# The two ends of a fused attention and mixture-of-experts kernel are recut

### What is the reference?

```python
def layer(x):                                  # x: 4 x 1024 x 256, float32
    q, k, v = (x @ w + b for w, b in ...)      # 16 heads of 128
    logits = einsum(q, k) / sqrt(128) - 1e10 * (1 - causal_mask)
    x = layernorm(x + softmax(logits) @ v @ w_o + b_o)
    shared = (silu(x @ Ws_gate) * (x @ Ws_up)) @ Ws_down        # hidden 352
    scores = softmax(x @ W_router)                              # 8 experts
    top 2 of the scores are the combine weights
    routed = sum over experts of combine * ((silu(x @ We_gate[e]) * (x @ We_up[e])) @ We_down[e])   # hidden 176
    return layernorm(x + routed + shared)
```

### Which lines change?

The last unit gets a step list of its own, without the query and key projections of a next unit. The turning of the first shared tile, the splitting of the shared gate and up weights (into the space of xT, which is free by then) and the statistics of the last batch are put into the last unit and TAIL. The output bias is added to a batch when it is loaded rather than when it is normalized. Pad rows are made once at the start of the kernel, in the space of a probability buffer: one copy goes to a DRAM tensor, pad_rows, another to the end of x_disp, and ScalarE waits for both before its first unit; the feed-forward part then copies pads from DRAM to DRAM. Five shared tiles stand ahead of the loop (EARLY = 5), ranking comes after the second third of the second tile, the rows are sent before expert weight pieces 6, 5 and 4 are converted, and the first tile behind the loop is turned within its last step. The diff is cut to its core.

```diff
+    before = steps
+    if final:
+        steps = [dict(s) for s in steps if not (s["kind"] in ("q", "k") and s["head"] == 2)]
+        for k, s in enumerate(s for s in steps if "full" in s):
+            s["full"] = k
+
     last = {}
-    for lap in range(2):
-        for s in steps:
+    for lap, taken in enumerate((before, steps)):
+        for s in taken:
             if "frees" in s:
...
+    def set_pads(self, pool, pads, trash, k):
+
+        columns = pads[:, :, self.D + 1:self.D + 2]
+        if k == 0:
+            pool.memset(pads, 0.0).then_inc(self.pads_set, 1)
+            pool.wait_ge(self.pads_set, 1)
+        else:
+            pool.wait_ge(self.pads_kept, 16)
+        pool.iota(columns, [[P, self.E], [1, 1]], self.PAD_TARGET + trash * self.E * P, 1,
+                  allow_small_or_imprecise_dtypes=True).then_inc(self.pads_set, 1)
+
     def add_bias(self, pool, b, k):
     def add_stats(self, dve, b, k):
-        self.wait(dve, "a_sum", b, k + 1)
+
         for i in range(2 * k, 2 * k + 2):
...
     FIRST_STEPS, _ = attention_schedule(first=True)
+    FINAL_STEPS, _ = attention_schedule(final=True)
+    MISSED = len([s for s in STEPS if "full" in s]) - len([s for s in FINAL_STEPS if "full" in s])
     ROUTE_STEPS = [attention_schedule(route=k)[0] for k in (1, 2, 3)]
-    TAIL = [s for s in STEPS if s["kind"] in ("turn", "pv") and s["unit"] == 0]
-    TAIL += [dict(s, full=k, bank=k, banks=1, free={"exp_done": 0, "proj_low_done": 0, "output_added": 0})
+    released = {"exp_done": 0, "proj_low_done": -MISSED, "output_added": 0}
+    TAIL = [dict(kind="front", c=c, bank=c, banks=1, free=released) for c in range(DC)]
+    TAIL += [s for s in STEPS if s["kind"] in ("turn", "pv") and s["unit"] == 0]
+    TAIL += [dict(s, full=k - MISSED, bank=k, banks=1, free=dict(released, **({"tok_low": k + 1} if k < DC else {})))
              for k, s in enumerate(s for s in STEPS if s["kind"] == "o")]
     TAIL = [dict(s, place=k) for k, s in enumerate(TAIL)]
+    TAIL += [dict(kind="stats", k=s["j"], place=s["place"] + 2.25) for s in TAIL if s["kind"] == "o"]
+    TAIL += [dict(kind="moments", place=len(TAIL) + 2.5)]
...
                             loads(b * PAIRS + g, g, (g + 1) % PAIRS)
+                        load_stream(b + 1)
                         loads(b * PAIRS + PAIRS, 0, 1)
-                        load_stream(b + 1)
                         with sp.Fori(1, ROUTES + 1) as g:
+                    load_stream(0)
                     loads(0, 0, 1)
-                    load_stream(0)
+                    sp.wait_ge(rt.pads_set, 2)
+                    sp.dma_start(rt.pad_rows.rearrange("(e p) d -> p e d", p=P), pads).then_inc(rt.pads_kept, 16)
+                    sp.wait_ge(rt.pads_set, 3)
+                    sp.dma_start(rt.x_disp[rt.E * rt.REGION:, :].rearrange("(e p) d -> p e d", p=P), pads).then_inc(rt.pads_kept, 16)
                     with sp.Fori(1, ROUTES + 1) as g:
...
                     rest_of_batch(B - 2)
-                    with sp.Fori(ROUTES + 1, PAIRS) as g:
-                        loads(g + (B - 1) * PAIRS, g, (g + 1) % PAIRS)
+                    with sp.Fori(ROUTES + 1, PAIRS - 1) as g:
+                        loads(g + (B - 1) * PAIRS, g, g + 1)
+                    load_o(B * PAIRS - 1, PAIRS - 1)
...
                                 made.then_inc(pv_done, 1)
+                            elif kind == "front":
+                                if s["c"] == 0:
+                                    pe.wait_ge(rt.sems["a_back"], rt.per["a_back"])
+                                for i in range(rt.TT):
+                                    made = pe.transpose(slot[:, i * P:(i + 1) * P], stream[:, i, s["c"] * P:(s["c"] + 1) * P], ident[:])
+                                made.then_inc(rt.turned, 1)
                             elif kind == "row":
...
                     run(0, BEFORE, 0)
+                    act.wait_ge(rt.pads_kept, 2 * 16)
                     run(0, FIRST_STEPS)
...
                             run(b * PAIRS + PAIRS + 1 + k, ROUTE_STEPS[k], route=b)
-                    with act.Fori(ROUTES + 1, PAIRS) as g:
+                    with act.Fori(ROUTES + 1, PAIRS - 1) as g:
                         run(g + (B - 1) * PAIRS, STEPS)
-                    run(B * PAIRS, TAIL)
+                    run(B * PAIRS - 1, FINAL_STEPS)
+                    act.wait_ge(ffn_in[0], 16 * 4)
+                    for m in range(2):
+                        act.activation(shared_gu[m][0], raw_shared[:, m * 2 * DS:(m + 1) * 2 * DS], ACT.Copy).then_inc(rt.shared_in_high, 1)
+                    run(B * PAIRS, TAIL, route=B - 1)
...
                     split(0, -1, "wqk1", raw_qk[1], 32)
-
-                    def bias_of(n, route, lo):
-                        wait_alone(pool, passed, output_added, at("output_added", n, 0))
+                    rt.set_pads(pool, pads, 0, 1)
+
+                    def bias_of(b, lo):
+
+                        if lo == 0:
+                            wait_alone(pool, passed, stream_in, b * 16 + 16)
                         for k in range(lo, lo + 2):
-                            rt.add_bias(pool, route, k)
+                            rt.add_bias(pool, b, k)
...
-                        if part == 1:
-                            bias_of(n, route, 0)
+                        if part == 0:
+                            bias_of(route, 0)
                         divide(n, 0, 0)
-                        if part == 1:
-                            bias_of(n, route, 2)
+                        if part == 0:
+                            bias_of(route, 2)
...
                     assert nth_full("qk", 2) == nth_full("qk", 2, FIRST_STEPS)
-                    run(0, FIRST_STEPS, OUTS)
                     pool.wait_ge(consts_in, 16)
+                    run(0, FIRST_STEPS, OUTS, 0, 0)
                     rt.set_consts(pool)
-                    with pool.Fori(1, PAIRS) as n:
+                    with pool.Fori(1, PAIRS - 1) as n:
                         run(n, STEPS, early)
                     with pool.Fori(0, B - 1) as b:
-                        run(b * PAIRS + PAIRS, STEPS, early)
+                        run(b * PAIRS + PAIRS - 1, STEPS, early)
+                        run(b * PAIRS + PAIRS, STEPS, early, 0, b + 1)
                         for part in (1, 2, 3):
                             run(b * PAIRS + PAIRS + part, STEPS, early, part, b)
-                        with pool.Fori(ROUTES + 1, PAIRS) as g:
+                        with pool.Fori(ROUTES + 1, PAIRS - 1) as g:
                             run(b * PAIRS + PAIRS + g, STEPS, early)
-        feed_forward(nc, rt, raw_shared, ffn_in, ffn_weights, out)
+                    n = B * PAIRS - 1
+                    divide(n, 0, 0)
+                    divide(n, 0, 1)
+                    divide(n, 1, 0)
+                    pool.wait_ge(slot_full, at("slot_full", n, nth_full("o", steps=FINAL_STEPS)))
+                    split(n, 0, "wo", raw_o, n * 16 + 16)
+                    divide(n, 1, 1)
+                    for m in range(2):
+                        pool.wait_ge(rt.shared_in_high, m + 1)
+                        pool.tensor_tensor(shared_gu[m][1], raw_shared[:, m * 2 * DS:(m + 1) * 2 * DS], shared_gu[m][0].bitcast(F32),
+                                           ALU.subtract).then_inc(rt.shared_in_low, 1)
+                    rt.add_rstd(pool, B - 1)
+
+        feed_forward(nc, rt, raw_shared, shared_gu, xT_rest, ffn_in, ffn_weights, out)
...
             def _(sp):
-                for i in (3, 1, 2, 5, 6, 4):
+                for i in (3, 1, 2, 6, 5, 4):
                     if i in AFTER:
                     load_piece(sp, i, raw, w_in, weights)
-                sp.wait_ge(pads_set, 2)
-                sp.dma_start(x_disp[E * REGION:SLOTS, :].rearrange("(e p) d -> p e d", p=P), pads).then_inc(pads_in, 16)
                 sp.wait_ge(tabled, 1)
-                sp.wait_ge(pads_set, 3)
                 for e in range(E):
                     end = sp.value_load(run_index[0:1, e:e + 1], min_val=e * REGION, max_val=e * REGION + TOKENS)
-                    sp.dma_start(x_disp[bass.ds(end, P), :], pads[:, e, :]).then_inc(pads_in, 16)
+                    sp.dma_start(x_disp[bass.ds(end, P), :], rt.pad_rows[e * P:(e + 1) * P, :]).then_inc(pads_in, 16)
                 sp.wait_ge(tabled, 2)
-                sp.wait_ge(pads_in, (E + 1) * 16)
+                sp.wait_ge(pads_in, E * 16)
                 sp.wait_ge(sent, (LAST + 1) * rt.per["a_sent"])
...
-                front("T", 0)
                 chunk(0, 0)
+                front("F", 6)
                 chunk(0, 1)
-                front("F", 6)
-                chunk(0, 2)
                 logits(6)
                 front("F", 7)
+                chunk(0, 2)
+                front("T", 1)
                 logits(7)
-                front("T", 1)
                 chunk(1, 0)
                 chunk(1, 1)
+                rt.rank(pe, LAST, rankB)
```

(161 more changed lines are left out.)

69 lines of the change are left out of this document (34 added, 35 removed).

### What does the profiler show before the change?

One profiled execution on the slowest core, in us unless ns is written; L12 is line 12 of the kernel. 1 busy time (PEld: TensorE's weight loads), 2 busy tenths in 40 slices (PEclk: granted clock), 3 DMA queues, 4 the chain that ended last, 5 costly groups with the idle time before them and its releaser, 6 DMA issues. The chain is left out here.

```text
span 2260.7 us, 47341 instructions
## 1 busy us (share of the span) xinstructions
PE 2160.3 (96%) x13613; PEld 1934.9 (86%) x13613; DVE 1635.7 (72%) x4579; ACT 1277.5 (57%) x2771; POOL 856.0 (38%) x1030
## 2 busy tenths in 40 slices
PE   7999999999999999999999999999999999869996
PEld 6899999988888999898888998888899998659985
DVE  5777777778777777777777777787777776655557
ACT  4555555555645555556555556556555555526654
POOL 3333333324326333234245333343363332354454
PEclk9999999999999999999999999999999999789998
DMA  3001000010001100100002000100010000233453
GB/s 102 19 19 37 19 19 19 19 34 20 20 15 40 57 19 19 34 25 20 12 23 72 19 19 19 38 16 20 20 58 19 19 14 5 73 99 123 123 185 105
DMA packets 96532, 92.43 MB, mean 41 GB/s; under 512 B 7528, under 2 KB 87928, under 8 KB 96344
## 3 DMA queue, kind: packets, MB, share of 16 engines
q1 hardware_dynamic: 89864, 72.40, 10.8%
q0 software_dynamic: 6480, 17.77, 2.1%
HBM read 66.07 MB, written 24.07 MB: 40 GB/s over the span
## 5 line engine op out<-in xcount | busy, mean ns | idle before, releaser
L1033 POOL TENSOR_SCALAR probs<-probs,inverse 128x128 f32<-128x128 f32 (+7 forms) x512 | 381.9, 748 | 793.7 <-DVE inverse L957 793.1
L874 ACT ACTIVATE probs<-banks,shift 128x128 f32<-128x128 f32 (+7 forms) x512 | 379.2, 741 | 266.9 <-DVE shift L951 262.5
L880 ACT ACTIVATE probsT_high<-turnP 128x512 fp32r<-128x512 f32 (+2 forms) x640 | 322.8, 531 | 180.9 <-PE turnP L808 173.7
L961 DVE TENSOR_TENSOR probsT_low<-turnP,probsT_high 128x512 fp32r<-128x512 f32 (+2 forms) x640 | 375.4, 604 | 21.1 <-ACT probsT_high L880 15.5
L808 PE MATMUL turnP<-ident,probs 128*128 128x128 f32 x2304 | 339.3, 272 | 0.3 <-issue 0.3
L948 DVE TENSOR_REDUCE row_max<-banks 128x1 f32<-128x128 f32 (+6 forms) x448 | 307.4, 686 | 0.0
L808 PEld LDWEIGHTS turnP<-ident,probs 128*128 128x128 f32 x2304 | 276.0, 140 | 31.0 <-issue 0.5
L727 PE MATMUL unitP<-probsT_high,v_low 128*128 128x512 f32 (+2 forms) x640 | 252.7, 395 | 12.0 <-DVE probsT_low L961 11.4
L798 PE MATMUL banks<-kT_high,qT_high 128*128 128x512 f32 (+2 forms) x768 | 235.6, 361 | 11.1 <-DVE qT_low L927 3.8
L727 PE MATMUL unitP<-probsT_low,v_high 128*128 128x512 f32 (+2 forms) x640 | 230.5, 360 | 0.0
L727 PE MATMUL unitP<-probsT_high,v_high 128*128 128x512 f32 (+2 forms) x640 | 230.1, 360 | 0.0
(11 more groups left out here) (263 smaller groups left out, 5240.2 us busy)
## 6 DMA issues: line engine op xcount, KB each, us to landing
x_stage<-x_disp SPq DMA_DIRECT2D x71, 129.0 KB
raw_wqk<-in_L_attn_w_q SPq DMA_DIRECT2D x66, 128.0 KB, 2.2
raw_wqk<-in_L_attn_w_k SPq DMA_DIRECT2D x66, 128.0 KB, 2.3
raw_wv<-in_L_attn_w_v SPq DMA_DIRECT2D x33, 256.0 KB, 2.9
raw_wo<-in_L_attn_w_o SPq DMA_DIRECT2D x32, 256.0 KB, 2.6
w_routed<-y_rows SPq DMA_DIRECT2D x8, 1024.0 KB, 13.7
x_stage<-in_L_attn_query SPq DMA_DIRECT2D x4, 1024.0 KB, 5.5
stream<-in_L_attn_query SPq DMA_DIRECT2D x4, 1024.0 KB, 5.6
```

Source lines behind the costliest of these rows:

```text
L874: act.activation(probs[quad][:, i, 0:keys], slot[:, at0:at0 + keys], ACT.Exp, bias=shift[:, row:row + 1], scale=SCALE, accum_out=row_sum[: ...
L880: act.activation(high, source, ACT.Copy).then_inc(turn_high, 1)
L961: dve.tensor_tensor(low, source, high.bitcast(F32), ALU.subtract).then_inc(turn_low_done, 1)
L1033: pool.tensor_scalar(r, r, inverse[:, row:row + 1], 1.0, ALU.mult, ALU.mult).then_inc(divided, 1)
```

### How long did it take before?

| what | before |
|---|---|
| time, median of three runs | 2262.32 us |
| time of the profiled execution | 2262.44 us |
| its span | 2260.7 us |
| PE busy (share of the span) | 2160.3 us (96%) |
| DVE busy | 1635.7 us (72%) |
| ACT busy | 1277.5 us (57%) |
| POOL busy | 856.0 us (38%) |
| slices 34 to 40 of 40, PE busy in tenths | 9 8 6 9 9 9 6 |
| same slices, granted clock in tenths | 9 7 8 9 9 9 8 |

### What was predicted before the run?

The matrix engine was taken to bound the middle, nearly untouched, and VectorE to be busier than it in the last 41 us. Terms: 2262 - 22 - 11 + 7 = 2236 us, range 2222 to 2249.

### Did it help?

Run time stayed within half a per cent, up by 0.38%.

The changed kernel takes 2271.89 us (median of six runs, 2271.27 to 2274.6) against 2263.43 us for the kernel before in the same comparison; the ratio is 1.0038, with an interval of [1.0026, 1.005]. It is slower. The profiled execution took 2271.8 us, its span is 2270.1 us, 9.4 us above the 2260.7 us of before.

A forecast was written before the change was run, and what follows sets the result against it.

The forecast's parts named there:

- -22 ahead of the experts' loop: Ahead of the experts' loop: idle time, dropped projections and clock, less the tile moved in, start the experts about 22 us sooner.
- -11 behind it: Behind the experts' loop: one tile fewer frees 12.7 us of TensorE; VectorE's eight sums and routed-row loads stay, so 11 counted.
- +7 at the start: At the start: ScalarE's first unit waits for two 1 MB pad transfers, 11 us, partly covered, so 7 us added.
- 25 of the 33 idle microseconds go: In the 140 us ahead of the experts' loop: 25 of the matrix engine's 33 idle us were to vanish.
- a tile in, +12.7: Ahead of the experts' loop: the shared tile that moves in costs 12.7 us.
- projections out, -5.6: Ahead of the experts: four query and key projections that nobody reads go, 4 x 1.41 = 5.6 us saved.
- clock, -4: Ahead of the experts' loop: 4 more us were to go through the matrix engine's granted clock.
- The strongest way to the other side: Start held up 20 us by pad transfers, experts unmoved, end bound by VectorE and loads: about 2275 us; slower given 0.05.

### Why was the prediction wrong?

The forecast was 2236 us (2222 to 2249) and faster, as a sum of -22 ahead of the experts' loop, -11 behind it and +7 at the start; the kernel came out at 2271.89 us against 2263.43, slower by 0.38%. By stages of the profiled executions it lost 8.5 us at the start, gained 5.7 ahead of the experts and lost 6.2 behind their loop. **The main cause: four waits in the changed kernel eat the gain.** They are an order of the final norms that closes a ring of waits through three engines (10.8 us), a VectorE operation stopped by GpSimd's weight conversions (8.7 us), ScalarE's wait for the pad transfers (8.1 us) and a block boundary held up by GpSimd (4.0 us). With these four taken away together, and the five tiles, the early first tile and the bias at load kept, the kernel took 2238.4 us, ratio 0.9891 [0.9864, 0.9918] to the kernel before. So most of the work that was to be saved was there. What failed is that the sum took old waits off and asked only at the start which new ones the change would make; the other three stand in none of its terms.

That 2238.4 lies close to 2236 confirms no term: in that run the start costs 0.5 us and not 7, the part ahead of the experts gains 18.3 and not 22, the end 4.2 and not 11, and the middle, equally long before and after the change (1823.6 us), happened to be 3.8 us shorter in that execution.

- **Behind the loop, -11 predicted, +6.2 measured (79.7 to 85.9 us).** The step took TensorE's 12.7 us for one tile off, let VectorE's work and the loads bound the rest, and never read the order of the queues. A final norm on ScalarE waits for GpSimd's 1/deviation and offset, which are made from the mean and variance (the moments) that VectorE computes. In the kernel before, a third of a tile lay between moments j and norm j; the change left none for norms 2 to 5, and each of them stands in ScalarE's queue ahead of the silu of the next third. ScalarE waited 32.4 us in seven waits for GpSimd's offset (6.5 before), and VectorE then waited for the silu. Putting each norm 0 to 5 one third later, nothing else, brought those waits to 5.8 us and the stretch to 75.1 us. That is 4.7 us below the kernel before, so even without the ring less than half of the 11 arrives. Part of the rest shows in that run's trace: three VectorE operations of 0.69 us took 2.73 to 2.75 us, each beside a sum of routed rows on GpSimd that lasted 2.4 us. No run tries the end without them.
- **Ahead of the experts, -22 predicted, -5.7 measured (-1.6 in the last unit, -4.0 behind it).** The term that failed is "25 of the 33 idle microseconds go". From the last unit's first exponent to the experts' first silu TensorE idled 33.0 us before and 26.3 after: 6.7 went. The other terms (a tile in, +12.7; projections out, -5.6; clock, -4) were to add 3.1 us of TensorE's work, and its busy time rose by 1.1 (145.1 to 146.2 us), so with tile and projections as priced the clock gave about 6 us, not 4. Two waits account for most of the idle time that stayed. One of 8.95 us, 1.06 before the change, is at the boundary between the attention and the feed-forward block, which opened 4.26 us after GpSimd's last operation, the 1/deviation of the last batch; with that operation moved behind the boundary the wait is 2.94 us and the experts start 4.0 us sooner after the last attention output. The other, 6.8 us, is for VectorE, one of whose operations took 8.25 us instead of 0.69 while GpSimd converted two pieces of weights (4.62 and 4.51 us); with those on VectorE at 2.28 us each, the experts start 8.7 us sooner. With all four waits taken away 13.4 us of idle time are left, so 19.7 of the 25 were there to be had.
- **The collision could be read from the trace before.** GpSimd's conversions and two operations of VectorE in the timeline of the kernel before (start us, us, engine, line, what):

```profile
1979.24 4.59 POOL L1286 TENSOR_TENSOR w_routed<-raw_more,w_routed 88x2048 fp32r<-88x2048 f32 x1 [1.34 <-ACT w_routed L1280]
1989.20 4.58 POOL L1286 TENSOR_TENSOR w_routed<-raw_shared,w_routed 88x2048 fp32r<-88x2048 f32 x1 [5.37 <-ACT w_routed L1280]
...
1979.38 4.48 DVE L406 COPY a_run<-a_posn 128x8 f32<-128x8 f32 x1
...
1991.02 3.31 DVE L1650 TENSOR_TENSOR hid_low<-hidden,hid_high 96x512 fp32r<-96x512 f32 x1 [0.70 <-ACT hid_high L1503]
```

A copy of 128x8 numbers took 4.48 us beside the first conversion, and an operation with both operands in SBUF, of the kind that took 8.25 us later, 3.31 us instead of 0.69 beside the second. The change did not invent the collision; it moved it to a place where TensorE waits for it. The Trainium skill, page "SBUF — State Buffer", section "Who interferes with whom", states that a VectorE instruction with two SBUF inputs contends with a GpSimd instruction that reads SBUF, and that the loser stops fully. The 8.25 us here agree; that it stayed stopped until two GpSimd instructions in a row were through is what this trace shows beyond it.

- **The start, +7 predicted, +8.5 measured.** The mechanism was right and the size a little small: the first pad transfer took 8.4 us to land and the second 5.2, one after the other. With the pad rows made in a place that is not needed until the last batch, so that ScalarE waits for neither, the first exponent starts at 25.22 us instead of 33.28, though both transfers are still made.
- **The strongest way to the other side** was named as pad transfers that hold the start by 20 us while the experts stay where they were and the end stays bound. Its direction was right and its chance of 0.05 much too low; its mechanism was right only in part. The start lost 8.5 us, not 20, the experts' loop began no sooner (first silu at 2029.38 against 2026.53 us) because the 5.7 us gained ahead of it were fewer than those 8.5, and the end did not stay but grew.

What stays open: the 4.26 us between GpSimd's last operation and the opening of the block were removed, not explained; and how much of the gain belongs to the fifth tile alone was not tried, since its order is spread over five engines.

### What carries over to other kernels?

When work is moved out of a stage, read the queues of the engines that remain: an operation that waits for another engine's result must not stand ahead of the operation which that engine needs next, and one third of a tile between moments and norm was worth 10.8 us here. Count idle time of the busiest engine as a gain only when, for each of its waits, you can name what ends it and why that will come sooner; and look for the waits that the change itself makes. A change that gathers several good moves should be timed stage by stage, since four waits hid 31 us of it.

### What did the runs show of the hardware?

A block boundary opened within half a microsecond when VectorE was last to arrive (its last operation ended at 1929.55 us, the first product started at 1930.02), and 4.26 us after GpSimd's last operation when GpSimd was, in each of the four runs traced with that order of work. A VectorE operation of 0.69 us, both of whose operands lie in SBUF, began 1.37 us into the first of two adjoining GpSimd operations and ended 0.55 us after the second, 8.25 us in all; it did not get in between them.
